# Value projections in eight PSUM banks, with the first two units' scores between the last ones

## The edit

The last four value projections of a batch go to the banks of `pp_`, `pq2` and `po`, in place of the banks of `ps` a second time. TensorE's order becomes projections 0 to 5, scores of unit 0, projection 6, scores of unit 1, projection 7, scores of unit 2, first transposition. Unit 0's scores wait for two projections taken out, unit 1's for four, the first transposition for all eight. VectorE adds the bias of projection 6 behind unit 0's maximum, and that of 7 behind unit 1's maximum and unit 0's inverse. The value weights' high part lies in the other half of the probability buffer, and is loaded again after all transpositions of the batch, instead of all but the last two units'.

```diff
-            vw_raw, vw_h = (x[:, 0:2, :].rearrange("p a (b c) -> p (a b) c", c=C) for x in (pr, pr_r))
+            vw_raw, vw_h = (x[:, 2:4, :].rearrange("p a (b c) -> p (a b) c", c=C) for x in (pr, pr_r))
...
+            def value_bank(i):
+                return banks[i] if i < 4 else (pp_[:, 0, :], pp_[:, 1, :], pq2[:, :], po[:, :])[i - 4]
...
-                        sp.wait_ge(half_turned, 2 * (UN2 - 2))
+                        sp.wait_ge(half_turned, 2 * UN2)
                         sp.dma_start(vw_raw, vpw_d).then_inc(vw_again, 16)
...
-                    if n >= 4:
+                    if i >= 4:
+                        pe.wait_ge(rest_kept, 4 * (b * HP + 1))
+                    elif b > 0:
                         pe.wait_ge(projection_used, n - 3)
...
-                            mm = nc.tensor.matmul(banks[i % 4], x, w[:, ci, :], start=(ci == 0 and k == 0),
+                            mm = nc.tensor.matmul(value_bank(i), x, w[:, ci, :], start=(ci == 0 and k == 0),
                                                   stop=(ci == CC - 1 and k == 2))
...
-                        pe.wait_ge(projection_used, 2 * VT * b + VT)
+                        pe.wait_ge(projection_used, 2 * VT * b + 2 * (v + 1))
...
                     pe.wait_ge(probs_ready, u + 1)
+                    if v == 0:
+                        pe.wait_ge(projection_used, 2 * VT * b + VT)
...
-                    for i in range(VT):
+                    for i in range(6):
                         values_of(b, i)
                     for v in range(UN2):
+                        if v == 1:
+                            values_of(b, 6)
                         scores(b, v)
+                        if v == 1:
+                            values_of(b, 7)
...
+                def add_bias(b, i):
+                    dve.wait_ge(projected, 2 * VT * b + i + 1)
+                    nc.vector.tensor_tensor(va[:, i, :], value_bank(i), sm("v_b"), ALU.add).then_inc(projection_used, 1)
+
...
-                    for i in range(VT):
-                        dve.wait_ge(projected, 2 * VT * b + i + 1)
-                        nc.vector.tensor_tensor(va[:, i, :], banks[i % 4], sm("v_b"), ALU.add).then_inc(projection_used, 1)
+                    for i in range(6):
+                        add_bias(b, i)
...
+                        if v == 0:
+                            add_bias(b, 6)
                         if v >= 1:
                             inverse(b, v - 1)
+                        if v == 1:
+                            add_bias(b, 7)
```

## What the kernel has to compute

```python
xn = (xg - mean) * jax.lax.rsqrt(var + EPS) ; xn = xn.reshape(b, c, T) * gn_w[None, :, None] + gn_b[None, :, None]
qkv = jnp.einsum('oc,bct->bot', qkv_w, xn) + qkv_b[None, :, None]
q, k, v = jnp.split(qkv.reshape(b * N_HEADS, 3 * ch, T), 3, axis=1)
weight = softmax(jnp.einsum('bct,bcs->bts', q * scale, k * scale))
a = jnp.einsum('bts,bcs->bct', weight, v).reshape(b, c, T)
return xn + jnp.einsum('oc,bct->bot', proj_w, a) + proj_b[None, :, None]
```

## Baseline

| | before |
|---|---|
| time, median of 3 runs | 3372.76 us (3371.51 to 3372.94) |
| profiled execution, its own time | 3373.06 us |
| span of its trace | 3371.3 us |
| TensorE busy | 3274.8 us, 97% |
| VectorE busy | 2559.8 us, 76% |
| ScalarE busy | 2143.8 us, 64% |
| GpSimd busy | 805.5 us, 24% |
| granted TensorE clock, mean | 0.989 of full speed |

### Its profile

How to read it: one execution, slowest core, us unless ns; L and a number is a source line. 1 busy time by engine, 2 the same in 40 slices (tenths; PEclk the granted TensorE clock), 3 DMA queues, 4 the chain that set the end, 5 groups by cost and what they waited for, 6 DMA issues and landing times. The chain is left out here.

```text
span 3371.3 us, 51692 instructions
## 1 busy us (share of the span) xinstructions
PE 3274.8 (97%) x18998; PEld 2070.7 (61%) x18998; DVE 2559.8 (76%) x3135; ACT 2143.8 (64%) x2835; POOL 805.5 (24%) x732
## 2 busy tenths in 40 slices
PE   6999999999999999999999999999999979999999
PEld 3555555555555555555555555554588867777787
DVE  6788888888888888888888888887533365664675
ACT  5677777777777777777777777776222224562564
POOL 1222222222222222222222222221111112341333
PEclk8999999999999999999999999999999989999999
DMA  2000000000000000000000000000100001112110
GB/s 84 6 2 1 2 2 1 2 1 2 2 1 2 1 2 2 1 2 1 2 2 1 2 1 2 1 1 13 63 26 25 13 0 45 32 26 63 26 40 37
DMA packets 33542, 45.13 MB, mean 13 GB/s; under 512 B 12320, under 2 KB 25120, under 8 KB 32160
## 3 DMA queue, kind: packets, MB, share of 16 engines
q1 hardware_dynamic: 33312, 42.00, 4.4%
HBM read 24.82 MB, written 4.59 MB: 9 GB/s over the span
## 5 line engine op out<-in xcount | busy, mean ns | idle before, releaser
L773 DVE SCALAR_TENSOR_TENSOR h1l<-p,h1h 128x1024 fp32r<-128x1024 f32 x1024 | 1205.9, 1219 | 268.5 <-ACT h1h L702 268.0
L702 ACT ACTIVATE h1h<-p 128x1024 fp32r<-128x1024 f32 x1024 | 995.0, 1024 | 495.3 <-PE p L608 495.1
L854 POOL TENSOR_TENSOR xr<-col_x,col_y 128x512 bf16<-128x512 bf16 x512 | 533.2, 1042 | 1775.5 <-PE p L608 1702.8
L620 PE MATMUL ring<-h1h,w2h 128*128 128x512 f32 x2048 | 862.0, 421 | 0.3 <-ACT h L708 0.3
L622 PE MATMUL ring<-h1h,w2l 128*128 128x512 f32 x2048 | 801.8, 391 | 0.0
L621 PE MATMUL ring<-h1l,w2h 128*128 128x512 f32 x2048 | 800.8, 391 | 0.0
L781 DVE TENSOR_SCALAR h<-ring,small 128x512 f32<-128x512 f32 x1024 | 718.5, 743 | 28.0 <-PE ring L622 28.0
L708 ACT ACTIVATE h<-ring,small 128x512 f32<-128x512 f32 x1024 | 704.1, 689 | 20.9 <-PE ring L622 18.0
L620 PEld LDWEIGHTS ring<-h1h,w2h 128*128 128x128 f32 x2048 | 384.1, 188 | 493.1 <-issue 428.3
L632 PE MATMUL sim<-h,small 128*32 128x512 f32 x4096 | 545.5, 605 | 0.0
L622 PEld LDWEIGHTS ring<-h1h,w2l 128*128 128x128 f32 x2048 | 384.9, 188 | 88.6
(11 more groups left out here) (206 smaller groups left out, 2908.5 us busy)
## 6 DMA issues: line engine op xcount, KB each, us to landing
raw<-in_w SPq DMA_DIRECT2D x16, 512.0 KB, 4.5
xs<-in_x SPq DMA_DIRECT2D x4, 1024.0 KB, 9.1
ao<-in_qkw SPq DMA_DIRECT2D x16, 256.0 KB, 4.5
qhl_r<-qlo SPq DMA_DIRECT2D x16, 256.0 KB, 4.0
khh<-khh SPq DMA_DIRECT2D x16, 256.0 KB, 4.9
kll<-kll SPq DMA_DIRECT2D x16, 256.0 KB, 5.1
out<-xs SPq DMA_DIRECT2D x16, 256.0 KB, 2.0
ow<-in_ow SPq DMA_DIRECT2D x1, 1024.0 KB, 14.4
```

The lines of the kernel that those rows point to most:

```text
L620: nc.tensor.matmul(o, w2h[:, :], h1h[:, u, cols], start=True, stop=False)
L702: nc.scalar.activation(h1h[:, 2 * (s % 2) + jb, :], p1[:, jb, :], ACT.Relu).then_inc(hi_done, 1)
L773: nc.vector.scalar_tensor_tensor(out=h1l[:, u, :], in0=p1[:, jb, :], scalar=0.0, in1=h1h[:, u, :].bitcast(fp32), op0=ALU.max, op1=ALU.subt ...
L854: nc.gpsimd.tensor_tensor(xr[:, s % 2, :, :], col_x[:, r % 2, m, :][:, None, :].to_broadcast([P, HH // 2, WW]), col_y[:, r % 2, m, :][:, : ...
```

## Timing with the edit

New time over old: 0.997, so close to no change.

| | before | after |
|---|---|---|
| time, median | 3371.86 us (3370.16 to 3372.94, 8 runs) | 3361.26 us (3359.54 to 3362.45, 8 runs) |
| ratio | | 0.997, 95% interval 0.9961 to 0.9979 |
| span of the trace | 3371.3 us | 3359.3 us |
| TensorE busy | 3274.8 us | 3268.2 us |
| granted TensorE clock, mean | 0.989 | 0.991 |

What follows compares the result with a forecast made beforehand. TensorE was taken to bound this stage. Each batch's ramp was to lose 6.59 - 1.26 - 1.86 = 3.47 us, 6.9 us in both, less some tenths for restarts, giving 3366.1 us, range 3364.8 to 3368.6.

Steps and rivals of the forecast that it cites:

- The ramp: Last value matmul to first transposition, each batch: of 6.59 us, 1.26 stay and 1.86 move ahead, so 3.47 go.
- The length of the work behind the ramp: Work after each batch's first transposition: the forecast gave no gain there; its counted saving was 6.9 us from both ramps.
- The sum: Both batches' ramps: 6.59 - 1.26 - 1.86 = 3.47 us saved each, 6.9 us in both, before some tenths for restarts.
- The strongest way to the other side: VectorE's softmax order: two 0.69 us bias additions swallow the gain, add 1.4 us a batch, 3375.6 us; slower 0.03.
- The later weight load: Value weights loaded some 4 us later; cast ends near 3050.4, first reader starts at 3088.53, so the delay is hidden.
- restarts: TensorE restarts in the ramps: some tenths of a us taken off the 6.9 us gain.

## Afterwards

### Why the prediction was wrong

**The ramp, right.** In each batch the ramp, from the last value matmul to the first transposition, took 6.59 us. The prediction reckoned that 1.26 us of it stay (the last bias addition) and that 1.86 us of score matmuls only move ahead, so that 3.47 us go per batch, 6.9 us in all. In the two traces the stretch from the first value matmul to the first transposition became 3.50 and 3.52 us shorter, and 1.28 and 1.22 us stayed of the ramp. The mechanism was right here: two projections cover the first unit's softmax, and the last bias addition holds the first transposition.

**The length of the work behind the ramp, wrong.** The sum stopped at the first transposition: it put the effect on all that comes behind at nothing, without a reason, and so took the second batch's attention to last as long after the change as before. This is the step that failed. Between the second batch's first transposition and the last matmul the time became 3.25 us shorter, 246.50 instead of 249.75 us. This is the main cause of the miss: in the kernel before, TensorE's granted clock fell to the 1.2 GHz level behind the second ramp and again behind the next wait of 2.06 us (0.51 over 3.1 us and 0.57 over 3.2 us of the windows), and after the change it didn't. 3.50, 3.52 and 3.25 us are 10.3 us, and the medians differ by 10.6. With most of the second ramp's idle filled by twelve matmuls that nobody reads, and nothing else changed, the ramp kept its length, the clock behind it stayed at 1.00 over 20 us, the last stretch shrank by 3.23 us and the median by 3.1: both falls need TensorE's idle there, and the order of the work need not change. With the change in the first batch alone the kernel gained 3.6 us and the fall remained; in the second batch alone it gained 6.8 us.

**What could have been read.** The rows before the change held the sign. A unit's eight transpositions took 1.09 us behind the first ramp and 1.58 us behind the second. The window of the second batch's attention showed a granted clock of 0.99 over 222 us, where a level of one half for some microseconds must be in the mean: one hundredth of 222 us is 2.2 us at full clock. The same window of the first batch has no such loss:

```profile
2818.00:3040.00 222.00, 211.43 (x1814) 170.83 (x1815) 147.97 (x271) 132.02 (x223) 95.33 (x80) 1.00 0.13 30
```

The two signs of the second batch stood in the rows that the sum was made from, and the sum uses neither; the equal 6.59 us of the two ramps gave no hint. Nor did the equal length of the two batches' attention, 227.7 us each from the first transposition to the first matmul of the output projection (2823.36 to 3051.06 and 3117.18 to 3344.87): the second batch, free of falls, takes 224.4 us (3108.51 to 3332.94). In the kernel after the change TensorE waited 5.6 us for GpSimd's probabilities in the first batch's attention and 2.4 us in the second's, which is the difference of 3.2 us (waits of the two stretches: us in total, times, longest):

```profile
PE pp_ L1307 <- POOL pr L1584: 5.6, 4, 1.6
...
PE pp_ L1307 <- POOL pr L1584: 2.4, 2, 1.6
```

**The strongest way to the other side, not seen.** VectorE's bias additions, now between its softmax steps, were to slow the first units and swallow the gain. The wait of 2.00 us for VectorE's copy at unit 2 of the first batch stayed as long as it was, and the attention behind that ramp took the same time as before, within 0.05 us (timeline of the kernel after):

```profile
2826.80 1.06 PE L1307 MATMUL pp_<-const,pr 128*128 128x128 f32 x8 [2.00 <-DVE ao L1490]
```

**The later weight load, right.** The value weights, loaded again after all transpositions of the batch, were to stay hidden. Their cast ends 34.1 us ahead of the first reader, 4.0 us less than before.

**Smaller parts** of the miss: the forecast was counted from 3372.76 us, the median of three runs, and eight runs gave 3371.86; and 0.3 us had been taken off the gain for restarts, which the measured 7.0 us of the two ramps do not show. Some 0.3 us between the medians lie in no stretch of the traces.

**Open.** Why the fall followed the second ramp and not the first, with 6.59 us and the same waits in both, no run shows; the change in the first batch alone moved the second ramp 4 us earlier and the fall came all the same. Nor does a run show why the kernel with eight banks but no interleaving had a fall at the end of the first batch, behind a wait of 0.88 us: the kernels before and after have that wait too, and no fall there. The stretches are read from one execution of each kernel.

### What to carry to other kernels

When a change removes TensorE's idle, price what stands behind the idle too: compare the duration of one and the same matmul group before and after each gap (here 1.09 against 1.58 us), and look at the granted clock in windows of a few microseconds, since a mean of 0.99 over 222 us hid 3.2 us. If two gaps of the same length are followed by different clocks, count both outcomes in the range. An independent projection whose result goes to a bank of its own is a good filler for the first softmax of a batch: here it brought the stretch from the last projection to the first transposition from 6.59 to 1.28 us. Of that, 1.86 us are scores that only moved ahead; 3.5 us were won, 1.1 of them by the banks alone.

### What the runs showed of the hardware

A fall of the clock can follow waits that are each short: the second ramp of the kernel before has 1.03, 1.98 and 0.39 us of lost issue time with matmuls between them, and half clock came behind it. It need not follow: behind the first ramp, with the same waits, the clock was 1.00. The wait of 2.06 us at the second batch's unit 2 was followed by half clock in the two kernels that keep the old second ramp and its fall (the kernel before, and the change in the first batch alone), and by full clock in the four where this ramp was shortened or filled (the change in both batches, in the second alone, the banks alone, the filled ramp). And matmuls that compute nothing of use, put into waits that exist anyway, bought back 3.2 us in the trace and 3.1 us in the median.
